# A Mamba layer, its feed-forward net and eight experts on eight cores: epsilon folded into the aggregate, the last norm by halves, two more split down projections, and all queues laid out anew

## The chip, the cores and the metric

The kernel runs on the 8 NeuronCores of one Trainium2 chip. Each core computes two of the 16 sequences by itself and reads all weights. The time is device microseconds of the slowest core.

## What is computed

Every core has two chunks (sequences) `c` of 256 tokens by 128 features.

```python
xn = layernorm(x)                                    # affine g1, b1 (norm 1)
xi, z = split(xn @ in_proj.T)                        # 256 channels each
xc = silu(conv4(xi) + conv_b)
dt, B, C = split(xc @ x_proj.T)                      # B, C: 16 states
dt = softplus(dt @ dt_proj.T + dt_b);  A = -exp(A_log)
h_t = exp(dt_t * A) * h_{t-1} + dt_t * B_t * xc_t    # 16 scans over 256 steps
y = (sum_n h[n] * C[n] + D * xc) * silu(z)
x1 = x + y @ out_proj.T
x2 = x1 + relu(layernorm(x1) @ w1.T + b1) @ w2.T + b2    # norm 2
x3 = layernorm(x + x2)                               # norm 3
acc = sum over 8 experts of (silu(x3 @ Wg) * (x3 @ Wu)) @ Wd    # Wg, Wu: 128x512
out = layernorm(x3 + acc)                            # norm 4
```

All norms use epsilon 1e-5. Everything is float32 in and out.

## The kernel before

There is one program with five queues (TensorE "PE", VectorE "DVE", ScalarE "ACT", GpSimd "POOL", and SyncE "SP", which issues nearly all DMAs). Each queue runs in its written order; semaphores join them.

**Scans.** Global scan number g is 0 to 15 for chunk 0, 16 to 31 for chunk 1. POOL makes the product u * B of each, `dbx(g)`, called w g in the tables, into one of 8 ring slots (w 0 is made on DVE, and w 1 to w 3 take B from copies; w 4 on take it from `b_rep`, a ring of four, loaded by `load_b`, "b q", for w 2q and w 2q+1). B and C rows reach DRAM by `store_bc(c)`, and "b q" reads them back broadcast to all partitions; b q may be issued when w 2(q-4)+1 is done. ACT makes the decays: `direct` into a bank, or `aside` into SBUF and later `bring` into a bank. DVE does `scan` and `read` (times C, which PE spreads into a bank, "c q"). The tables write chunk 1's scan and read as 0 to 15, so "scan 1" there is g = 17. PE sums chunk 0's slots (`sum_y`); for chunk 1 POOL sums the first twelve (`add n`) and PE adds that sum and the last four (`sum_chain`, `sum 12` to `sum 15`). Then come `gate`, `out_proj`, norm 2, `turn_h`, ffn1/relu/ffn2, norm 3, `turn_x` and the split of x into a high and a low part (`split_x`, called high_x on ACT).

**Experts.** There are 16 pairs p per chunk (two per expert), global number g = 16c + p. PE's `gates(g)` and `ups(g)` each do six fp32r matmuls of 256 columns (w_lo x_hi, w_hi x_hi, w_hi x_lo). ACT's `silu` and DVE's `times` make hm(g). `down(g)` follows two pairs later. Unsplit, it does two fp32 matmuls; for g in SPLITS it does six fp32r ones, for which ACT makes hm_hi and DVE hm_lo of every such pair, and ACT and POOL make wd_hi and wd_lo once per expert (`split_down k`, expert (SPLITS.start//2 + k) % 8). `gates(g)` waits for hm(g-2), `ups(g)` for silu(g-1). ACT does hm_hi(g-1) right behind silu(g), DVE hm_lo(g-1) right behind times(g), both ahead of what the tables place beside g. SPLITS starts at 14 and ends ahead of 30; the last two pairs are computed already transposed (`down_turned`), straight into the layout of norm 4. `w_hi`/`w_lo` are made by ACT (`split_hi e`) and POOL (`split_lo e`) from a staging ring of three experts; "expert e" is its load and waits for split_lo e-3.

**Norms.** DVE does bn_stats and bn_aggr for two blocks of 128 tokens, POOL adds epsilon (`ve`) and raises to the power -0.5 (`rstd`), DVE subtracts and multiplies. Numbers k = 0 to 3 stand for norms 1 to 4; "rsqrt 1 0" is norm 2 of chunk 0.

**Order.** The tables PE_AT, DVE_AT, ACT_AT, POOL_AT and SP_AT give each movable step a place; `placed` sorts them, and each queue has a skeleton (scans of chunk 0, then pairs g) beside which they are set. Only the order within a queue comes of it. `wake(n)` is n small bf16 matmuls on zeros.

Of the kernel before, what the change touches and what calls it, by code (L numbers as in the profile page):

```python
# [42 lines left out]
ACT_AT = {"split_hi 0": -37.9, "copy_in 1": -37.8, "split_hi 1": -36.85, "aside 2": -24.85, "aside 3": -24.3,  # L43
          "split_hi 3": -24.2, "aside 4": -24.1, "aside 5": -23.9, "scale_x": -23.8, "aside 6": -23.55,
# [6 lines left out]
          "turned_h": 13.36, "split_down 3": 13.42, "relu 0": 13.48, "relu 1": 13.54, "relu 2": 14.45,  # L51
          "relu 3": 14.8, "split_down 4": 15.15, "high_x": 15.8, "split_down 5": 16.8, "take_sum": 17.45,
          "split_down 6": 22.8, "split_down 7": 26.8}
POOL_AT = {"w 1": -56.85, "w 2": -55.55, "w 3": -52.267, "w 4": -52.133, "w 5": -51.32, "w 6": -51.24,
# [1200 lines left out]
```

## Time and profile before

| | before |
|---|---|
| runs shown | 154.23 and 170.99 us, median 162.61 |
| profiled execution | 154.76 us |
| its span (slowest core, core 2) | 153.0 us; cores 150.8 to 153.0 |
| busy PE / DVE / ACT / POOL | 92% / 71% / 66% / 61% |
| granted clock by core | 0.991 to 1.000 |

The span runs from the first to the last instruction of a core; the rest of the execution's time, 1.76 us, lies around it. In the profile's rows "PEclk" is the clock granted to PE as a share of 2.4 GHz. Pair 0 starts on PE at 63.93 us, pair 16 at 111.49, and PE's last matmul ends at 148.04.

### The profile page before, as it was taken

The numbers are of one execution on the slowest core, as the hardware profiler recorded it, in microseconds if no ns is written. First come the engines' busy times: TensorE is split into PE (matmuls) and PEld (weight loads), VectorE is DVE, ScalarE is ACT, GpSimd is POOL, SyncE is SP. The second block draws the span as 40 slices with busy tenths as digits, with TensorE's granted clock in tenths as the row PEclk, the third lists the DMA queues.
The fourth block names the chain that finished last, engine by engine and source line by source line (L and its number), as shares of the span: only waits on it lengthen the run. The fifth ranks groups of instructions, "written<-read, shape, count | busy, mean of one in ns | idle before, by whom it ended". The sixth has DMA issues, their size and how long they took to land.

```text
span 153.0 us, 2793 instructions; the slowest of 8 cores (150.8 to 153.0 us)
## 1 busy us (share of the span) xinstructions
PE 140.2 (92%) x936; PEld 118.5 (77%) x936; DVE 108.5 (71%) x194; ACT 100.8 (66%) x195; POOL 94.0 (61%) x90
## 2 busy tenths in 40 slices
PE   7697869879989999999999999999999999999970
PEld 5475738454556969899999986889899999999960
DVE  0466899999997995799988984630675556666731
ACT  5667999999999979883565581136456546465410
POOL 4220368999999999999999999924332003031001
PEclk9999999999999999999999999999999999999998
DMA  5793777955695412766600000000000000000011
GB/s 81 229 289 105 93 79 231 248 151 130 164 159 172 159 51 96 144 171 168 110 0 2 6 0 0 0 0 4 0 0 4 0 0 0 0 4 0 0 36 34
DMA packets 11506, 11.94 MB, mean 78 GB/s; under 512 B 1213, under 2 KB 7397, under 8 KB 11493
## 3 DMA queue, kind: packets, MB, share of 16 engines
q1 hardware_dynamic: 11205, 11.68, 31.0%
q10 hardware_dynamic: 288, 0.09, 0.4%
q8 instruction: 7, 0.11, 0.3%
q14 instruction: 6, 0.05, 0.1%
HBM read 11.45 MB, written 0.33 MB: 77 GB/s over the span
## 4 chain that ended last, share of the span: by engine, by line
PE 53%; DMA 15%; POOL 13%; DVE 9%; issue 6%; ACT 1%; POOLq 1%; SPq 1%; DVEq 0%
DMA b_rep<-bc_dram 12%; PE ps_f L520 7%; PE ps_d L477 6%; POOL slots L1133 6%; PE ps_d L481 6%; PE ps_d L478 6%; PE ps_c L481 3%; PE ps_c L477 3%; PE ps_c L478 3%; PE ps_f L518 3%; PE ps_f L516 3%; PE ps_f L517 2%; PE ps_y L440 2%; DMA xf<-x 2%; DVE xn L879 2%
## 5 line engine op out<-in xcount | busy, mean ns | idle before, releaser
L1133 POOL TENSOR_TENSOR slots<-u,b_rep 128x512 f32<-128x512 f32 x31 | 39.1, 1293 | 10.7 <-DVE b_rep L944 8.6
L951 DVE TENSOR_TENSOR_SCAN slots<-ps_d,slots 128x512 f32<-128x512 f32 (+1 forms) x33 | 38.4, 1181 | 1.5 <-POOL slots L1133 0.9
L1164 POOL TENSOR_TENSOR wd_lo<-w_down,wd_hi 128x512 fp32r<-128x512 f32 x8 | 10.8, 1356 | 24.0 <-ACT wd_hi L746 24.0
L477 PE MATMUL ps_d<-x_hi,w_lo 128*128 128x256 f32 x84 | 24.8, 296 | 0.0
L752 ACT ACTIVATE sg<-ps_d 128x512 f32<-128x512 f32 x21 | 12.5, 596 | 18.3 <-PE ps_d L481 18.3
L481 PE MATMUL ps_d<-x_lo,w_hi 128*128 128x256 f32 x84 | 23.4, 279 | 0.0
L478 PE MATMUL ps_d<-x_hi,w_hi 128*128 128x256 f32 x84 | 23.4, 278 | 0.0
L1011 DVE TENSOR_TENSOR hm<-sg,ps_d 128x512 f32<-128x512 f32 x21 | 14.3, 680 | 8.8 <-PE ps_d L481 7.2
L1158 POOL TENSOR_TENSOR w_lo<-w_stage,w_hi 128x1024 fp32r<-128x1024 f32 x8 | 19.1, 2384 | 0.0
L427 PE MATMUL ps_y<-slots,ident 128*128 128x512 f32 x30 | 15.2, 606 | 1.8 <-DVE slots L960 1.8
L477 PEld LDWEIGHTS ps_d<-x_hi,w_lo 128*128 128x128 f32 x84 | 15.8, 188 | 0.4 <-issue 0.3
L960 DVE TENSOR_TENSOR slots<-slots,ps_c 128x512 f32<-128x512 f32 x25 | 16.1, 671 | 0.0
L478 PEld LDWEIGHTS ps_d<-x_hi,w_hi 128*128 128x128 f32 x84 | 15.8, 188 | 0.2
L481 PEld LDWEIGHTS ps_d<-x_lo,w_hi 128*128 128x128 f32 x84 | 15.8, 188 | 0.0
L1142 POOL TENSOR_TENSOR chain<-chain,slots 128x512 f32<-128x512 f32 x12 | 15.5, 1291 | 0.3
L752 ACT ACTIVATE sg<-ps_c 128x512 f32<-128x512 f32 x11 | 6.6, 596 | 13.0 <-PE ps_c L481 13.0
L698 ACT ACTIVATE ps_d<-dt,a_neg 128x255 f32<-128x255 f32 x36 | 14.9, 461 | 0.0
L520 PE MATMUL ps_f<-hm,w_down 128*128 128x256 f32 x56 | 14.3, 378 | 0.0
L1115 POOL TENSOR_SCALAR ve<-mv 128x2 f32<-128x2 f32 x8 | 1.8, 223 | 19.2 <-DVE mv L873 19.2
L477 PE MATMUL ps_c<-x_hi,w_lo 128*128 128x256 f32 x44 | 13.0, 296 | 0.0
L481 PE MATMUL ps_c<-x_lo,w_hi 128*128 128x256 f32 x44 | 12.4, 281 | 0.0
L478 PE MATMUL ps_c<-x_hi,w_hi 128*128 128x256 f32 x44 | 12.2, 278 | 0.0
(175 smaller groups left out, 335.8 us busy)
## 6 DMA issues: line engine op xcount, KB each, us to landing
b_rep<-bc_dram SPq DMA_DIRECT2D x14, 256.0 KB, 6.1
w_stage<-wg SPq DMA_DIRECT2D x8, 256.0 KB, 3.3
w_stage<-wu SPq DMA_DIRECT2D x8, 256.0 KB, 4.6
w_down<-wd SPq DMA_DIRECT2D x8, 256.0 KB, 6.6
w_sb<-w SPq DMA_DIRECT2D x2, 256.0 KB, 7.2
xf<-x SPq DMA_DIRECT2D x2, 128.0 KB, 4.3
win_sb<-win SPq DMA_DIRECT2D x1, 256.0 KB, 5.0
...
```

Source lines behind the costliest of these rows:

```text
L427: mm(ps_y[:, :], ident[:, :], slot(n), start=False, stop=False).then_inc(y_summed, 1)
L477: mm(dst[:, tile(i)], w_lo[:, e, part, f], x_hi[:, c, :], start=True, stop=False)
L478: mm(dst[:, tile(i)], w_hi[:, e, part, f], x_hi[:, c, :], start=False, stop=False)
L481: last = mm(dst[:, tile(i)], w_hi[:, e, part, f], x_lo[:, c, :], start=False, stop=True)
L520: last = mm(acc, w_down[:, e, f], hm[:, p % 2, t], start=False, stop=stop)
L698: last = fn(dst[:, t, 1:L], dt[:, c, t * L + 1:(t + 1) * L], ACT.Exp, scale=a_neg[:, t, n:n + 1])
L752: fn(sg[:, p % 2, :], gate_bank(g)[:, :], ACT.Silu).then_inc(silu_ready, 1)
L951: nc.vector.tensor_tensor_scan(slot(g)[:, at], decay(g)[:, at], slot(g)[:, at], 0.0, ALU.mult, ALU.add).then_inc(scanned, 1)
L960: tt(both(slot(g)), both(slot(g)), twice(bank[:, tile(n % 2)]), ALU.mult).then_inc(read_out, 1)
L1133: tt(both(slot(g)), both(u[:, c, :]), twice(b_rep[:, q % B_RING, tile(g % 2)]), ALU.mult).then_inc(w_ready, 1)
L1142: tt(chain[:, :], chain[:, :], slot(NS + n), ALU.add).then_inc(chained, 1)
L1158: tt(w_lo[:, e, :, :], w_stage[:, e % STAGE_RING, :, :], w_hi[:, e, :, :].bitcast(F32), ALU.subtract).then_inc(w_lo_made, 1)
```

## The change

1. **Epsilon.** `stats` has nine columns per block. The last three are set once at the start to a count of 0, a mean of 0 and a sum of squares of 128 * 1e-5, so that bn_aggr over nine columns gives the variance plus epsilon. `ve` goes, and POOL raises bn_aggr's output itself.
2. **Last norm by halves.** `down_turned` puts tokens 0 to 127 into ps_y and 128 to 255 into ps_c[0], finishes the first half first, and signals each. DVE does stats and aggregate of each half as it comes, POOL one power per half, and there are two stores of 64 KB for one of 128 KB.
3. **Splits.** SPLITS starts at 12, so that down 12 and down 13 are split too. The first split expert is 6, the next 7, then 0 to 5.
4. **Orders.** All five tables are new. Wakes: 27 for 24 ahead of the transpose of norm 3 of chunk 0; none around turn_x (7 and 6 before). In many steps the order of two waits is swapped.

```diff
-    SPLITS = range(PAIRS - 2, NCH * PAIRS - 2)
+    SPLITS = range(PAIRS - 4, NCH * PAIRS - 2)
...
-        stats = sb("stats", [P, 4, NCH, NJ, 6])
+        stats = sb("stats", [P, 4, NCH, NJ, 9])
...
+                for j in range(NJ):
+                    for i in range(2):
+                        last = mm(dst[j][:, blk(j)], hm[:, p % 2, i * L + j * P:i * L + (j + 1) * P],
+                                  w_down[:, e, blk(2 * half + i)], start=(p == PAIRS - 2 and i == 0),
+                                  stop=(p == PAIRS - 1 and i == 1))
+                    if p == PAIRS - 1 or j == NJ - 1:
+                        last.then_inc(down_done, 1)
...
                     if name == "turn_x":
-                        wake(7, ps_c[0])
                         turn23(2, 1, ps_d[1])
-                        wake(6, ps_c[0])
...
-            wake(24, ps_m)
+            wake(27, ps_m)
             turn23(2, 0, ps_e[2])
...
+            def last_norm(j, src):
+                dve.wait_ge(down_done, NCH * PAIRS + j)
+                nc.vector.bn_stats(stats[:, 3, 1, j, 0:6], src[:, blk(j)]).then_inc(ln_steps[3], 1)
+                dve.wait_ge(ln_steps[3], 2 + j)
+                nc.vector.bn_aggr(mv[:, 3, 1, j, :], stats[:, 3, 1, j, :]).then_inc(ln_var[3], 1)
+
+            def last_norm_end(j, src):
+                dve.wait_ge(ln_rstd[3], 2 + j)
+                ts(res[:, 1, j, :], src[:, blk(j)], mv[:, 3, 1, j, 0:1], rstd[:, 3, 1, j:j + 1],
+                   ALU.subtract, ALU.mult).then_inc(res_ready, 1)
...
+            counts = stats.rearrange("p k c j s -> p (k c j) s")
+            nc.vector.memset(counts[:, :, 6:8], 0.0).then_inc(eps_set, 1)
+            nc.vector.memset(counts[:, :, 8:9], DM * EPS).then_inc(eps_set, 1)
...
                 pool.wait_ge(ln_var[k], c + 1)
-                nc.gpsimd.tensor_scalar(ve[:, k, c, :], mv[:, k, c, :, 1], EPS, None, ALU.add).then_inc(ln_eps[k], 1)
-                pool.wait_ge(ln_eps[k], c + 1)
-                tt(rstd[:, k, c, :], ve[:, k, c, :], minus_half[:, :], ALU.pow).then_inc(ln_rstd[k], 1)
+                tt(rstd[:, k, c, :], mv[:, k, c, :, 1], minus_half[:, :], ALU.pow).then_inc(ln_rstd[k], 1)
```

The orders that result, where they matter (a bare number is a pair):

```
POOL before: w 1..6, add_bias, w 7 8, split_lo 0, w 9..11, split_lo 1, w 12..18, split_lo 2, w 19 20, rsqrt 1 0,
             w 21, add 0, split_lo 3, add 1, w 22, rsqrt 2 0, ... w 30, add 9..11, w 31, split_lo 6
POOL after:  add_bias, w 1..6, split_lo 0, w 7..10, split_lo 1, w 11..16, split_lo 2, w 17..21, rsqrt 1 0,
             w 22, add 0..2, w 23, rsqrt 2 0, ... add 10, w 30, add 11, split_lo 6, w 31
SP before:   down 0, store_bc 0, down 1, b 2..5, down 2, tail_weights, b 6, down 3, b 7, store_bc 1, expert 3, b 8,
             expert 4, b 9, down 4, b 10 11, ...
SP after:    store_bc 0, b 2, down 0 1, b 3..7, tail_weights, down 2, store_bc 1, down 3, b 8 9, down 4, b 10..12,
             expert 3, ...
DVE before:  ... read 15, gate 0 1, times12, norm2, norm2_end, times13, norm3, times14, norm3_end, split_x
DVE after:   ... read 15, gate 0, times11, gate 1, norm2, times12, norm2_end, times13, norm3, times14, norm3_end, split_x
ACT before:  silu13, turned_h, split_down 3, relu 0 1, silu14, relu 2 3, silu15
ACT after:   silu13, turned_h, relu 0 1, split_down 3, relu 2, silu14, relu 3, silu15
PE before:   gates11, ups11, down9, sum_chain, sum 12..14, gates12, ups12, sum 15, down10, out_proj; turn_y at pair 28
PE after:    gates11, sum_chain, ups11, sum 12 13, down9, sum 14, gates12, sum 15, ups12, down10, out_proj; turn_y at 18
```

DVE's order from scan 0 to gate 1 of chunk 0 is the same before and after, and so is what follows up to norm2_end: scan 16, norm2, read 16, scan 17, norm2_end.

## Rows read from the trace of the kernel before

**Rows 1.** Windows: us, then busy us (instructions) of each engine, PEclk, DMA share, GB/s

```profile
17.75:49.05 31.30, 27.97 (x119) 17.13 (x118) 29.93 (x39) 30.52 (x62) 29.11 (x23) 1.00 0.75 171
111.49:145.63 34.14, 34.14 (x292) 34.14 (x293) 22.50 (x40) 19.31 (x35) 5.48 (x6) 1.00 0.00 1
```

**Rows 2.** Timeline of POOL, norm 1 of chunk 0: start, duration, instruction, [idle before]

```profile
4.99 0.22 POOL L1115 TENSOR_SCALAR ve<-mv 128x2 f32<-128x2 f32 x1 [2.32 <-DVE mv L873]
5.29 0.72 POOL L1117 TENSOR_TENSOR rstd<-ve,minus_half 128x2 f32<-128x2 f32 x1
```

**Rows 3.** Timelines of POOL and DVE, 23 to 30 us

```profile
23.42 3.75 POOL L1133 TENSOR_TENSOR slots<-u,b_rep 128x512 f32<-128x512 f32 x3 [1.74 <-DMA b_rep<-bc_dram]
27.11 1.43 POOL L1148 TENSOR_TENSOR xb<-xf,b_rows 128x256 f32<-128x256 f32 x2
...
29.87 1.22 DVE L951 TENSOR_TENSOR_SCAN slots<-ps_d,slots 128x512 f32<-128x512 f32 x1 [0.30 <-POOL slots L1133]
```

**Rows 4.** Tile b_rep, its 14 loads: from issue to landing

```profile
DMA to landing us min/median/max: 4.2/6.1/7.4
```

**Rows 5.** Timelines of DVE and POOL, norm 2 of chunk 0

```profile
51.35 0.25 DVE L873 BATCH_NORM_AGGREGATE mv<-stats 128x2 f32<-128x6 f32 x2
...
53.77 0.73 DVE L879 TENSOR_SCALAR xn<-ps_d,mv,rstd 128x128 f32<-128x128 f32 x2 [0.47 <-POOL rstd L1117]
...
52.69 0.25 POOL L1115 TENSOR_SCALAR ve<-mv 128x2 f32<-128x2 f32 x1
```

**Rows 6.** Timeline of PE, the wakes behind the feed-forward stretch

```profile
59.95 2.78 PE L350 MATMUL ps_f<-idle 128*128 128x256 bf16 x24
```

**Rows 7.** Timelines of POOL and PE, end of chunk 1's scans

```profile
90.87 2.37 POOL L1158 TENSOR_TENSOR w_lo<-w_stage,w_hi 128x1024 fp32r<-128x1024 f32 x1
...
95.67 1.02 PE L440 MATMUL ps_y<-slots,ident 128*128 128x512 f32 x2
```

**Rows 8.** An unsplit down (from the chain) and the start and end of a split one (PE's timeline)

```profile
80.59 0.86 PE ps_f L520 x4
...
115.17 0.28 PE L516 MATMUL ps_f<-hm_hi,wd_hi 128*128 128x256 f32 x1
...
115.89 0.28 PE L477 MATMUL ps_c<-x_hi,w_lo 128*128 128x256 f32 x1
```

**Rows 9.** The chain ahead of turn_h; timelines of ACT and DVE, change of chunk

```profile
100.91 0.20 issue
...
104.15 0.59 ACT L752 ACTIVATE sg<-ps_d 128x512 f32<-128x512 f32 x1
...
105.50 0.47 ACT L732 ACTIVATE tap_diag<-ps_y,par 128x256 f32<-128x256 f32 x1
...
108.43 0.65 DVE L1011 TENSOR_TENSOR hm<-sg,ps_d 128x512 f32<-128x512 f32 x1
109.72 0.60 DVE L879 TENSOR_SCALAR xn<-x,mv,rstd 128x128 f32<-128x128 f32 x2 [0.64 <-POOL rstd L1117]
```

**Rows 10.** Timelines of DVE and POOL, the last norm

```profile
148.06 0.49 DVE L869 BATCH_NORM_STATS2 stats<-ps_y 128x6 f32<-128x128 f32 x2 [2.21 <-PE ps_y L531]
148.59 0.25 DVE L873 BATCH_NORM_AGGREGATE mv<-stats 128x2 f32<-128x6 f32 x2
149.97 0.73 DVE L879 TENSOR_SCALAR xn<-ps_y,mv,rstd 128x128 f32<-128x128 f32 x2 [1.14 <-POOL rstd L1117]
...
149.23 0.71 POOL L1117 TENSOR_TENSOR rstd<-ve,minus_half 128x2 f32<-128x2 f32 x1
```

**Rows 11.** Tile bc_raw, the two stores of B and C: from issue to landing

```profile
DMA to landing us min/median/max: 1.5/1.5/1.5
```

**Rows 12.** The page's DMA issues: engine, count, KB each, median us to landing

```profile
w_sb<-w SPq DMA_DIRECT2D x2, 256.0 KB, 7.2
```

**Rows 13.** Windows around 20 us, columns as in rows 1

```profile
19.00:20.70 1.70, 0.43 (x2) 0.03 (x1) 1.70 (x3) 1.61 (x5) 1.52 (x2) 1.00 1.01 48
20.70:24.00 3.30, 3.27 (x15) 2.16 (x16) 3.30 (x4) 3.30 (x8) 1.56 (x2) 1.00 0.82 201
```

More of the change, by code:

```diff
@@ L25 @@
 PACKED = _at
-PE_AT = {"c 2": -39.2, "conv 1": -38.55, "c 3": -38.2, "z 1": -37.85, "x_proj 1": -36.85, "c 4": -35.85,
[3 rows of a table removed]
+PE_AT = {"c 2": -39.85, "conv 1": -39.55, "c 3": -39.2, "z 1": -38.2, "x_proj 1": -37.55, "c 4": -36.267,
[3 rows of a table added]
          "ffn1 1": 14.5, "ffn1 2": 14.657, "ffn1 3": 14.714, "ffn2 0": 14.771, "ffn2 1": 14.829, "ffn2 2": 14.886,
[1 row of a table removed]
-DVE_AT = {"split_bc 1": -36.55, "dt_x 1": -34.2, "scan 0": -8.2, "read 0": -7.85, "scan 1": -7.55, "scan 2": -6.85,
[7 rows of a table removed]
-ACT_AT = {"split_hi 0": -37.9, "copy_in 1": -37.8, "split_hi 1": -36.85, "aside 2": -24.85, "aside 3": -24.3,
-          "split_hi 3": -24.2, "aside 4": -24.1, "aside 5": -23.9, "scale_x": -23.8, "aside 6": -23.55,
[6 rows of a table removed]
[L51 to L54, printed above, removed]
[11 rows of a table removed]
-SP_AT = {"down 0": 0.8, "store_bc 0": 1.45, "down 1": 2.4, "b 2": 2.5, "b 3": 2.733, "b 4": 2.867, "b 5": 4.15,
[4 rows of a table removed]
[1 row of a table added]
+DVE_AT = {"split_bc 1": -36.55, "dt_x 1": -34.85, "scan 0": -8.55, "read 0": -7.85, "scan 1": -7.2, "read 1": -6.2,
[7 rows of a table added]
+ACT_AT = {"copy_in 1": -37.55, "split_hi 0": -34.267, "split_hi 1": -34.133, "aside 2": -24.55, "aside 3": -24.2,
+          "aside 4": -23.85, "aside 5": -23.3, "aside 6": -23.2, "aside 7": -23.1, "scale_x": -22.925,
[6 rows of a table added]
+          "split_down 2": 12.8, "turned_h": 13.4, "relu 0": 13.5, "relu 1": 13.7, "split_down 3": 13.8,
+          "relu 2": 13.9, "relu 3": 14.45, "split_down 4": 15.4, "high_x": 15.5, "split_down 5": 16.8,
+          "take_sum": 17.8, "split_down 6": 19.8, "split_down 7": 23.45}
+POOL_AT = {"add_bias": -71.2, "w 1": -65.85, "w 2": -61.55, "w 3": -59.55, "w 4": -58.2, "w 5": -57.85, "w 6": -46.9,
[11 rows of a table added]
+SP_AT = {"store_bc 0": 1.4, "b 2": 1.5, "down 0": 4.45, "down 1": 6.375, "b 3": 6.45, "b 4": 6.525, "b 5": 6.8,
[4 rows of a table added]
 def placed(table, start, end):
@@ L201, in build @@
         ln_var = [sem(f"ln_var{k}") for k in range(4)]
-        ln_eps = [sem(f"ln_eps{k}") for k in range(4)]
         ln_rstd = [sem(f"ln_rstd{k}") for k in range(4)]
@@ L310, in store, with store_half @@
                 sp.dma_start(out[c, :, :].rearrange("(j p) d -> p j d", p=P), res[:, c, :, :]).then_inc(stored, DMA)
+            def store_half(j):
+                sp.wait_ge(res_ready, 2 + j)
+                sp.dma_start(out[1, blk(j), :], res[:, 1, j, :]).then_inc(stored, DMA)
             for c in range(NCH):
@@ L333, in _ @@
                     sp.dma_start(w2_sb[:, :, :], w2.rearrange("(k p) n -> p k n", p=P)).then_inc(tailw_loaded, DMA)
-            for c in range(NCH):
-                store(c)
-            sp.wait_ge(stored, DMA * NCH)
+            store(0)
+            for j in range(NJ):
+                store_half(j)
+            sp.wait_ge(stored, DMA * (1 + NJ))
         @block.tensor
@@ L487, in gates @@
                 pe.wait_ge(w_hi_made, p // 2 + 1)
+                since(pe, hm_ready, g - 1)
                 if p == 0:
                     pe.wait_ge(x_hi_ready, c + 1)
-                since(pe, hm_ready, g - 1)
                 project(g, 0, gate_bank(g), gates_full)
@@ L507, in down @@
                 if split:
+                    pe.wait_ge(wd_lo_made, split_turn(e) + 1)
                     pe.wait_ge(hm_lo_ready, g - SPLITS.start + 1)
[L509 removed]
                 else:
+                    pe.wait_ge(wd_loaded[e], DMA)
                     pe.wait_ge(hm_ready, g + 1)
[L512 removed]
                 for i in range(2):
@@ L525, in down_turned @@
                     pe.wait_ge(res_ready, 1)
-                pe.wait_ge(hm_ready, PAIRS + p + 1)
                 e, half = divmod(p, 2)
                 pe.wait_ge(wd_loaded[e], DMA)
-                for i in range(2):
-                    for j in range(NJ):
-                        last = mm(dst[:, blk(j)], hm[:, p % 2, i * L + j * P:i * L + (j + 1) * P],
-                                  w_down[:, e, blk(2 * half + i)], start=(p == PAIRS - 2 and i == 0 and j == 0),
-                                  stop=(p == PAIRS - 1 and i == 1 and j == NJ - 1))
-                last.then_inc(down_done, 1)
+                pe.wait_ge(hm_ready, PAIRS + p + 1)
+                for j in range(NJ):
+                    for i in range(2):
[4 more added lines that the diff above has]
+                        last.then_inc(down_done, 1)
             def add_turned(dst):
@@ L538, in add_turned @@
                 for j in range(NJ):
-                    mm(dst[:, blk(j)], yT[:, blk(j)], ident[:, :], start=False, stop=False)
+                    mm(dst[j][:, blk(j)], yT[:, blk(j)], ident[:, :], start=False, stop=False)
             def turn4(dst):
@@ L648, in evac1 @@
             def evac1(c, src):
+                act.wait_ge(par_loaded, DMA)
                 act.wait_ge(turned[0], c + 1)
-                act.wait_ge(par_loaded, DMA)
                 fn(xnT[:, c, TAPS - 1:], src[:, 0:L], ACT.Identity, scale=col("g1"), bias=col("b1")).then_inc(xnT_ready, 1)
@@ L729, in relu @@
             def relu(c, f, src):
+                since(act, ffn2_done, c)
                 act.wait_ge(ffn1_done, FFT * c + f + 1)
-                since(act, ffn2_done, c)
                 fn(fh[:, f, :], src[:, 0:L], ACT.Relu, bias=col("ffn_b1", f)).then_inc(fh_ready, 1)
@@ L868, in ln_stats @@
                 for j in range(NJ):
-                    last = nc.vector.bn_stats(stats[:, k, c, j, :], src[:, blk(j)])
+                    last = nc.vector.bn_stats(stats[:, k, c, j, 0:6], src[:, blk(j)])
                 last.then_inc(ln_steps[k], 1)
+                if k == 0 and c == 0:
+                    dve.wait_ge(eps_set, 2)
                 dve.wait_ge(ln_steps[k], c + 1)
@@ L890, in evac1 @@
             def evac1(c, src):
+                dve.wait_ge(par_loaded, DMA)
                 dve.wait_ge(turned[0], c + 1)
-                dve.wait_ge(par_loaded, DMA)
                 ts(xnT[:, c, TAPS - 1:], src[:, 0:L], col("g1"), col("b1"), ALU.mult, ALU.add).then_inc(xnT_ready, 1)
@@ L1105, in _ @@
                 beside(g, g + 1)
-            norm4(1, ps_y)
-            norm4_end(1, ps_y)
+            for j in range(NJ):
+                last_norm(j, (ps_y, ps_c[0])[j])
+            for j in range(NJ):
+                last_norm_end(j, (ps_y, ps_c[0])[j])
         @block.gpsimd
@@ L1200, in _ @@
             rsqrt(3, 0)
-            rsqrt(3, 1)
+            for j in range(NJ):
+                pool.wait_ge(ln_var[3], 2 + j)
+                tt(rstd[:, 3, 1, j:j + 1], mv[:, 3, 1, j, 1:2], minus_half[:, j:j + 1], ALU.pow).then_inc(ln_rstd[3], 1)
 def kernel(L0_attn_x, L0_attn_in_proj_w, L0_attn_conv_w, L0_attn_conv_b, L0_attn_x_proj_w, L0_attn_dt_proj_w,
```

39 lines of the change are left out of this document (17 added, 22 removed), and 64 rows, old and new, of tables (ACT_AT, DVE_AT, PE_AT, POOL_AT).

## The prediction

> **What bounds the kernel now.** I read the page's busy shares first, then the busy time by stage, then the timelines of DVE, POOL, ACT, PE and SP across each seam between stages. PE is busy 92% of the span, but the average hides three regimes. From 17.75 to 49.05 us the scans of chunk 0 fill DVE: 29.93 of 31.30 us [rows 1]. From the first expert pair at 63.93 us PE is the bound: in the stretch of chunk 1 it is busy 34.14 of 34.14 us [rows 1]. Between the two, and at the change of chunk (101 to 111 us), one serial path of norms, transposes and matmuls decides, and there an engine that is "off the path" matters because its queue is in order. So the sum is made of seams: what moves the start of pair 0, what moves the start of pair 16, what PE itself no longer does, and the tail.
>
> **The opening and DVE's stage.** Epsilon comes out of bn_aggr, so in each norm one POOL instruction goes. In the first norm `ve` starts at 4.99 and the power at 5.29 [rows 2]: 0.30 us, instruction and hop, and nothing covers it, since PE, ACT and DVE all wait for that norm. Every later start up to the first scan follows it. The three extra columns of the aggregate I price at nothing (two of today's take 0.25 us in all), the two extra memsets lie in DVE's wait for x. Term: -0.30.
>
> In DVE's stage I find one wait on another engine, 0.30 us for a POOL product at 29.87 [rows 3]. POOL is late there because it sat 1.74 us until 23.42 for the first broadcast row pair (b 2), and because `add_bias` runs in its saturated stretch for 1.4 us [rows 3]. The change puts add_bias ahead of w 1, where POOL is idle, and issues b 2 right behind the store of B and C, ahead of down 0 and down 1. Such loads take 4.2 to 7.4 us, 6.1 in the median [rows 4]; b 2, behind down 1, took 7.2. Issued at about 15.5 it lands between 19.7 and 22.9, by the median at 21.6; POOL asks for it at 21.4. So POOL reaches w 7 one to three us earlier and DVE's wait goes. Term: -0.30. DVE's own queue in this stage is unchanged, so no more can come from it.
>
> **The seam before pair 0.** rsqrt of norm 2 starts only at 52.69, although its variance was there at 51.6: POOL was working off w 19 and w 20 [rows 5]. DVE, after scan 1, then waits 0.47 us for it [rows 5]. In the new order POOL does w 1 to w 21 at 1.25 each (three take 3.75 [rows 3]) and three split_lo at 2.33 from 17.2 on, with the one wait of 0.45 behind w 1 left: it arrives at about 51.0, with w 21 done as well; rstd is there by 51.8, and DVE comes out of scan 1 at 52.7. Term: -0.47, all of the wait and no more, because scan 1 still stands ahead of norm2_end. From there the path is turn, hT, ten fp32 groups on PE back to back up to 59.95 [rows 6], which keep their length. For norm 3 POOL now has w 22, w 23 and add 0 to 2 (five of 1.25, 6.3 us) behind rsqrt 1 and must be free at 59.8; it is, as long as it is no more than about 1 us late. There scan 4 on DVE, 1.2 us like every scan [rows 3], stands between the aggregate and norm3_end, so the 0.30 us saved on POOL is worth nothing at this norm. The wakes ahead of the turn rise from 24 to 27, 0.32 us more of PE, against a path that gets no shorter (24 take 2.78 [rows 6]): I charge +0.10. The many waits whose order is swapped (the late one now last) I take at -0.10, bounds 0 and -0.3: a hop in the chain costs 0.02 to 0.2 us. Start of pair 0: -1.07, with bounds from -0.3 to -1.4.
>
> **Chunk 0's pairs.** PE's queue is the same but for small exchanges; each wait it meets must already be met. The tightest I find: POOL now runs split_lo 6 ahead of w 31, so w 31 ends at 91.4 instead of 90.9, where split_lo 6 starts now and runs 2.37 [rows 7], scan 15 and read 15 at 93.2, and PE, 1 us early, wants sum 15 at 93.9: it stood at 95.67 [rows 7], and now comes ahead of ups 12, 0.7 us earlier in PE's queue. Slack 0.7 us. split_hi 6 on ACT must wait for expert 6, which is loaded only after split_lo 3, ahead of silu 5; reckoned the same way it leaves ups 6 about as much. Term: 0, bound +0.8.
>
> **The splits.** An unsplit down projection takes 0.86 us of PE; the six fp32r matmuls of a split one take 0.72 (115.17 to 115.89) [rows 8]. Two more pairs: -0.28 of PE. Neither adds a weight split (there are eight before and after; only all are due two pairs, 4.3 us, earlier, and ACT and POOL are idle enough there), but each adds a hm_hi on ACT and a hm_lo on DVE. For pair 12 the DVE step fits into idle time. Pair 13 is another matter: hm_hi(13) stands on ACT behind silu 14, ahead of relu 3; hm_lo(13) stands on DVE behind times 14 and ahead of norm3_end.
>
> **The change of chunk.** Gained: PE's wait of 0.20 for the norm ahead of turn_h [rows 9] goes with `ve` (-0.20), down 12 gives -0.14. Lost: relu 3 ran at 105.50 with silu 14 (0.59 us from 104.15) done [rows 9]; now silu 14 and hm_hi 13 stand ahead of it, it starts about 1.1 us later, and ffn2 3 wants it 0.7 to 0.8 later than it ran: +0.35. At norm3 the power would end 0.30 us earlier, but DVE now does times 14 (108.43, 0.65) and then hm_lo (0.6) and is free at 109.68, where norm3_end started at 109.72 [rows 9]: 0. PE loses the seven wakes ahead of turn_x and stalls instead, because down 13 must wait for hm_lo 13; its 0.72 us end when the turn is due: 0, and the 0.14 of that split is not seen. The six wakes behind the turn cost only what x_lo allows: -0.05. Sum: -0.05, bounds -0.6 (relu 3 in time) and +0.8. From pair 16 on PE runs as before; turn_y moves ahead by ten pairs at the same price, and finds yT ready.
>
> **The tail.** Now: PE ends at 148.04, two stats from 148.06, two aggregates from 148.59, ve, the power at 149.23 (0.71), two normalisations 149.97 to 150.70, the store [rows 10]. New: PE finishes half 0 0.45 us before its end; its stats and aggregate (half of 0.49 and of 0.25 [rows 10], each with a hop) end at 148.08, its power runs from 148.17. Half 1 has its variance at 148.55. What a power over one column costs no row shows. Bounds: 0.71, as for two columns, and 0.36. With 0.71 the second waits for the first and ends at 149.60; with 0.36 at 149.0. Then one normalisation of 0.36 instead of two: 149.98 or 149.4, against 150.70: -0.7 to -1.3. A POOL instruction that only adds takes 0.22 for the same two columns [rows 2], so at least 0.2 of the power is likely fixed; I take 0.55, which gives -0.95. The last store is half the size; 0 to -0.2, taken as 0.
>
> **Sum.** -0.30 -0.30 -0.47 +0.10 -0.10 -0.05 -0.95 = -2.07 us. The profiled execution took 154.76 us (span 153.0); that gives 152.7 and a span of 150.9. The median of the two runs shown, 162.61, lies between 154.23 and 170.99; the profiled one agrees with the lower, and I forecast for such an execution.
>
> **Rivals.**
> (a) Slower: the second store of B and C. tail_weights (three loads) and down 2 now stand on SP behind b 7, which waits for w 7, so they are issued from about 28.8, just ahead of store_bc 1 at 32.9; b 8 follows only when that store has landed. Before, the store met a nearly empty queue and landed in 1.5 us [rows 11]. If it queues behind the weights, which themselves took 7.2 us to land [rows 12], it lands at 40.1, b 8 (issued 40.6, 6.1 us [rows 4]) at 46.7, and POOL, in order, is 5.5 us late at w 16 (due at 41.2); rsqrt of norm 2 starts at 56.5, its power ends at 57.2, and norm2_end comes 3.5 us later than the 53.77 of before instead of 1.07 earlier: 154.76 + 2.5 = 157.3. It makes the kernel slower once the store takes some 4.7 us, and costs nothing up to 2.7. By volume, 0.9 MB at the 201 GB/s seen with the queue full [rows 13], the weights and b 7 are through between 34.5 and 36, 1.6 to 3.1 us after its issue, which speaks against it. The Trainium skill, "DMA: Bandwidth & Descriptors", section on queues, rings and completion order, says that each engine takes the descriptors of a ring in order; by that the 32 KB store does wait for all that was issued ahead of it, and the outcome hangs on their volume alone.
> (b) b 2 is slow by itself, not through down 1: while it moved, the DMA engines gave 48 GB/s [rows 13]. Then it lands near 23, POOL gains only add_bias, and the rsqrt order (w 23 and add 2 for split_lo 3) eats that: the start of pair 0 gains 0.3 to 0.4; 153.3.
> (c) All covers hold and the late terms come out at their good ends: -1.4 -0.5 -1.3 = -3.2; 151.5.
> (d) PE's stall of 1.2 us near 107, where wakes stood, lets its clock fall. A pair at half the clock costs 2.1 us more, so one such pair cancels the change and two make it slower (156.9). Against it: PE had 0.43 us of work in the 1.70 us from 19.00 and the granted clock stayed 1.00 there and after [rows 13]. The Trainium skill, "TensorE: Matmul & The Clock Gate", Part 1, has the clock halve after an idle window; the trace shows gaps of this size without that.
>
> **How the numbers follow.** Forecast 0.51, (a) 0.12, (b) 0.16, (c) 0.15, (d) 0.03, anything else 0.03. Two per cent, 3.1 us, is about what a measurement tells from no change. Over 2% faster needs all of (c): 0.16. Over 2% slower is the worse half of (a), two pairs of (d), and the rest: 0.08. Within: 0.76. The range runs from a little under (c), 151.0, to where (a) begins to cost, 155.3.
>
> **What the next profile would show.** No `ve` line; POOL's first DMA wait under 0.5 us; x at norm2_end without a POOL wait; gates 0 at about 62.9; the six L516 to L518 matmuls for pairs 12 and 13, the second behind a PE gap of about 1 us; gates 16 at about 110.3; last matmul to last normalisation 1.7 us instead of 2.66. A POOL wait for b 8, PE gaps between 64 and 97 us, or a clock under 1.00 behind 107 us would make it wrong.

## The result, and the profile after

| | before | after |
|---|---|---|
| median of the runs on the same chip | 154.24 us | 158.17 us (the lowest 156.33) |
| ratio, 95% interval | 1 | 1.0225, 1.0187 to 1.0262 |
| profiled execution | 154.76 us | 157.69 us |
| spans of the cores | 150.8 to 153.0 us | 150.8 to 155.9 us |
| granted clock by core | 0.991 to 1.000 | 0.978 to 1.000 |

The change makes the kernel slower by 1.9 to 2.6 per cent. Executions in which a whole die ran at a lower clock (here 170.20 and 172.84 us of after and 170.99 of before) are left out of every ratio and count in this document; beside the runs m1, n7, n8 and n9 below the kernel before had no other executions, so they have no ratio. I had forecast 152.7 us and 151.0 to 155.3, so both the sign and the range are wrong.

Look at the cores first. Spans and clocks of four of them, after:

```profile
core 1: 154.6 us, clock 1.000
...
core 4: 155.9 us, clock 0.978
core 5: 151.2 us, clock 0.996
...
core 7: 150.8 us, clock 0.997
```

My sum gave a span of 150.9 us for the slowest core. Cores 5 and 7 have 151.2 and 150.8, but that is no gain: the fastest core of before had 150.8 already. The others are late in two ways, core 1 at full clock and core 4 at a lower one. The time of the kernel is that of its slowest core; before, all eight lay within 2.2 us, now they lie within 5.1.

**Core 1: the second store of B and C.** Timelines of SP, POOL and DVE, the landings of tile bc_raw and of down 2, and two windows (columns as in rows 1), after, core 1:

```profile
31.95 1.23 SPq L291 DMA_DIRECT2D w_down<-wd  x1
33.88 0.45 SPq L296 DMA_DIRECT2D bc_dram<-bc_raw  x1
39.74 0.37 SPq L291 DMA_DIRECT2D w_down<-wd  x1
40.15 0.97 SPq L302 DMA_DIRECT2D b_rep<-bc_dram  x2
...
46.32 1.27 POOL L1148 TENSOR_TENSOR slots<-u,b_rep 128x512 f32<-128x512 f32 x1 [4.06 <-issue]
56.02 0.70 POOL L1132 TENSOR_TENSOR rstd<-mv,minus_half 128x2 f32<-128x2 f32 x1
...
56.75 0.73 DVE L882 TENSOR_SCALAR xn<-ps_d,mv,rstd 128x128 f32<-128x128 f32 x2 [3.03 <-POOL rstd L1132]
...
DMA to landing us min/median/max: 1.5/3.7/5.8
...
w_down<-wd SPq DMA_DIRECT2D x1, 256.0 KB, 7.6
...
30.00:32.00 2.00, 2.00 (x9) 1.04 (x7) 1.79 (x3) 1.97 (x3) 2.00 (x3) 1.00 0.07 8
32.00:34.00 2.00, 0.76 (x5) 0.35 (x3) 1.90 (x6) 2.00 (x6) 2.00 (x3) 1.00 0.69 89
```

The second store, issued at 33.88, took 5.8 us, where both took 1.5 before [rows 11]. Down 2, issued ahead of it at 31.95, took 7.6: both landed at 39.6 to 39.7. Only then does SP go on to down 3 and b 8. POOL stands 4.06 us at w 16 until 46.32; the row names no releaser ("issue"), but b 8, issued at 40.2, landed at 46.2. POOL's power for norm 2 starts at 56.02 (on core 2 of before that norm started on POOL at 52.69, [rows 5]), DVE waits 3.03 us for it, and pair 0 starts at 66.6 us. On the eight cores the store took 5.5, 5.8, 5.1, 3.9, 4.8, 3.2, 5.4 and 4.0 us.

**Core 4: PE's clock.** Windows of after, core 4, columns as in rows 1, with the POOL and PE rows that stand ahead of the first and the second fall:

```profile
26.68 1.26 POOL L1148 TENSOR_TENSOR slots<-u,b_rep 128x512 f32<-128x512 f32 x1 [2.51 <-DMA b_rep<-bc_dram]
35.37 0.36 PE L398 MATMUL ps_f<-bc,dtw_hi 104*128 104x256 f32 x1 [2.94 <-DVE bc_raw L931]
...
32.00:34.00 2.00, 0.43 (x3) 0.19 (x1) 2.00 (x4) 2.00 (x6) 2.00 (x3) 1.00 0.05 9
34.00:36.00 2.00, 0.63 (x5) 0.66 (x6) 1.90 (x4) 0.73 (x2) 2.00 (x2) 1.00 0.72 119
36.00:38.00 2.00, 2.00 (x4) 0.79 (x3) 2.00 (x3) 1.47 (x3) 2.00 (x2) 0.57 1.03 328
38.00:40.00 2.00, 2.00 (x5) 0.86 (x3) 2.00 (x4) 1.97 (x4) 2.00 (x3) 0.57 0.52 151
...
112.40 0.36 PE L518 MATMUL ps_f<-hm_hi,wd_hi 128*128 128x256 f32 x1 [1.25 <-DVE hm_lo L1021]
114.14 0.36 PE L480 MATMUL ps_d<-x_hi,w_lo 128*128 128x256 f32 x1 [0.57 <-ACT x_hi L737]
...
116.00:118.00 2.00, 2.00 (x11) 2.00 (x11) 1.07 (x2) 1.25 (x3) 0.67 (x1) 0.50 0.00 0
```

B 3 is now issued behind down 0 and down 1. On this core POOL waits 2.51 us for it, DVE comes late, PE has 1.06 us of work in 4, and its clock falls to the 1.2 GHz level for most of 36 to 40 us. The gate, and with it pair 0, comes 3.7 us later than on core 7 (52.22 against 48.51). At the change of chunk PE waits 1.25 us for hm_lo 13 and 0.57 us for x_hi, and its clock falls again. Core 7 has nearly the same two waits and keeps its clock:

```profile
108.69 0.36 PE L518 MATMUL ps_f<-hm_hi,wd_hi 128*128 128x256 f32 x1 [1.29 <-DVE hm_lo L1021]
110.42 0.36 PE L480 MATMUL ps_d<-x_hi,w_lo 128*128 128x256 f32 x1 [0.56 <-ACT x_hi L737]
...
110.00:114.00 4.00, 3.58 (x28) 3.49 (x29) 2.91 (x5) 2.09 (x5) 1.21 (x2) 1.00 0.00 0
```

**The tail**, after, core 7, against [rows 10]: last matmuls, stats, the two powers, last normalisation.

```profile
146.45 0.61 PE L533 MATMUL ps_c<-w_down,hm 128*128 128x128 f32 x4
146.65 0.30 DVE L1032 BATCH_NORM_STATS2 stats<-ps_y 128x6 f32<-128x128 f32 x1 [1.72 <-PE ps_y L533]
147.26 1.06 POOL L1218 TENSOR_TENSOR rstd<-mv,minus_half 128x1 f32<-128x1 f32 x2 [8.57 <-DVE mv L1034]
148.36 0.41 DVE L1038 TENSOR_SCALAR xn<-ps_c,mv,rstd 128x128 f32<-128x128 f32 x1
```

From PE's end at 147.06 to 148.77 it is 1.71 us, on every core.

### The profile page after: what moved, and what is told of

It reads as the page before. It is cut to its first block, busy times and chain, and to the rows that moved or that the text cites. A ratio compares the mean times of both kernels' runs of the same rounds, so it can differ in the third digit from the quotient of the medians.

```text
span 155.9 us, 2786 instructions; the slowest of 8 cores (150.8 to 155.9 us)
## 1 busy us (share of the span) xinstructions
PE 141.1 (90%) x930; PEld 120.0 (77%) x930; DVE 110.9 (71%) x198; ACT 102.4 (66%) x197; POOL 92.4 (59%) x83
## 4 chain that ended last, share of the span: by engine, by line
PE 73%; DVE 8%; DMA 8%; POOL 4%; issue 3%; ACT 2%; POOLq 0%; DVEq 0%; ACTq 0%
PE ps_y L430 7%; PE ps_f L522 7%; PE ps_d L480 6%; PE ps_d L484 6%; PE ps_d L481 6%; DMA b_rep<-bc_dram 5%; PE ps_f L353 4%; PE ps_c L484 3%; PE ps_c L480 3%; PE ps_c L481 3%; PE ps_f L518 3%; PE ps_f L519 3%; PE ps_f L520 3%; PE ps_y L443 2%; PE ps_y L353 2%
## 5 line engine op out<-in xcount | busy, mean ns | idle before, releaser
L480 PE MATMUL ps_d<-x_hi,w_lo 128*128 128x256 f32 x84 | 25.8, 307 | 0.6 <-ACT x_hi L737 0.6
L430 PE MATMUL ps_y<-slots,ident 128*128 128x512 f32 x30 | 16.6, 659 | 1.2 <-DVE slots L963 1.2
L1132 POOL TENSOR_TENSOR rstd<-mv,minus_half 128x2 f32<-128x2 f32 x7 | 4.9, 703 | 15.6 <-DVE mv L876 15.5
L480 PE MATMUL ps_c<-x_hi,w_lo 128*128 128x256 f32 x44 | 13.7, 310 | 0.0
L1021 DVE TENSOR_TENSOR hm_lo<-hm,hm_hi 128x512 fp32r<-128x512 f32 x18 | 13.3, 737 | 0.0
```

What stands on the lines that cost most here:

```text
L430: mm(ps_y[:, :], ident[:, :], slot(n), start=False, stop=False).then_inc(y_summed, 1)
L480: mm(dst[:, tile(i)], w_lo[:, e, part, f], x_hi[:, c, :], start=True, stop=False)
```

## The experiments

Two theories stood against each other. S: the second store, queued behind bulk loads, makes b 8, POOL and norm 2 late. C: PE's clock falls behind stretches in which it lacks work. Eighteen runs followed. "Low clock" counts, over all executions kept, the cores whose mean granted clock was under 0.990; one fall of 3 to 4 us brings a core there. In the executions of the kernel before that the ratios of the added runs use, 3 of 352 cores were that low.

| run | median us | ratio (95%) | low clock |
|---|---|---|---|
| after | 158.17 | 1.0225 (1.0187 to 1.0262) | 36 of 80 |
| e1_store_first | 158.16 | 1.0241 (1.0188 to 1.0294) | 18 of 32 |
| e2_b3_early | 156.84 | 1.0037 (0.9944 to 1.0131) | 14 of 32 |
| e3_both | 155.67 | 0.9993 (0.9899 to 1.0087) | 7 of 32 |
| e4_both_wakes | 155.97 | 1.0106 (1.0076 to 1.0137) | 2 of 32 |
| w1_wakes_only | 157.93 | 1.0212 (1.0166 to 1.0258) | 11 of 32 |
| h1_order_wakes | 155.66 | 1.0100 (1.0061 to 1.0138) | 2 of 32 |
| n1_norms_only | 151.83 | 0.9835 (0.9813 to 0.9856) | 0 of 32 |
| nw_no_wakes | 154.62 | 1.0023 (0.9998 to 1.0048) | 9 of 80 |
| n2_splits | 153.15 | 0.9920 (0.9894 to 0.9945) | 0 of 48 |
| n3_splits_nowakes | 153.39 | 0.9939 (0.9915 to 0.9963) | 20 of 80 |
| nt_weights_late | 156.55 | 1.0137 (1.0083 to 1.0192) | 21 of 32 |
| n5_b2_first | 151.56 | 0.9819 (0.9797 to 0.9841) | 1 of 24 |
| n5_again | 151.60 | 0.9823 (0.9795 to 0.9850) | 0 of 48 |
| m1_down3_behind | 154.38 | none | 1 of 24 |
| n8_new_pool | 154.73 | none | 1 of 32 |
| n7_b3_early | 151.5 and 151.84 | none | 0 of 16 |
| f1_fixed_no_splits | 153.38 | 0.9917 (0.9885 to 0.9948) | 5 of 96 |

The medians are over all executions; for m1, n7 and n8 they are over those kept, and are set against the 154.3 us that the kernel before took beside the other runs; n9 has no time at all.

The ratios of e2, e3 and f1 flatter them. They rest on the fastest two of four, two of four and eight of twelve executions, and the ones left out (for e2 157.95 and 158.75 us) are long mostly by falls of the clock, which belong to what is being measured. The means over all their executions give 1.015, 1.006 and 0.995; for after, the same reckoning changes nothing (1.0226).

**The changed kernel, mended from outside.** First the order of SP alone.

```diff
 e1:  ... b 7,
-     tail_weights, down 2,
      store_bc 1, down 3, b 8, b 9,
+     tail_weights, down 2,
      down 4 ...
 e2:  store_bc 0, b 2,
+     b 3,
      down 0, down 1,
-     b 3,
 e3:  both.   e4:  both, and wake(7) ahead of turn_x, wake(6) behind it
 w1:  the wakes alone
```

> The changed kernel, but SP issues the three tail weights and down 2 behind b 9 instead of ahead of the second store of B and C. Theory S (the store queued behind bulk loads is what costs): the store lands in 1.5 to 2.5 us on every core instead of 3.2 to 5.8, POOL's wait at w 16 goes from up to 4.1 us to under 1, cores 0, 1 and 6 fall from 153.0 to 154.6 us to under 152, and the ratio to before goes from 1.0225 to about 1.00 to 1.01. Theory C (PE's clock falls, first after the starved stretch near 34 us that the late b 3 makes, then at the change of chunk): the slowest core still shows a granted clock of 0.975 to 0.990 and the ratio stays at 1.015 to 1.02.

The store landed in 1.5 us on all cores again, and nothing was gained. POOL still waited 1.7 to 3.3 us at w 16 on six cores, for b 8. The slowest core's clock, 0.978, is as theory C has it; but b 8 is late without a late store, which neither theory had. Tile bc_raw and POOL, e1, core 3:

```profile
DMA to landing us min/median/max: 1.5/1.5/1.5
...
45.88 1.27 POOL L1148 TENSOR_TENSOR slots<-u,b_rep 128x512 f32<-128x512 f32 x1 [3.31 <-issue]
```

> The changed kernel, but SP issues b 3 right behind b 2, ahead of down 0 and down 1. Theory S: the second store is untouched, the ratio stays at 1.015 to 1.022, the delayed cores still start pair 0 some 3 us late. Theory C: POOL's wait at w 6 (up to 2.5 us) and DVE's at w 7 (up to 2.3) go, PE is no longer starved between 32 and 36 us, no core shows half clock at 36 to 40 us, and the ratio falls to about 1.01.

No core of the profiled execution fell near 36 us, as theory C has it; but the four executions took 154.15 to 158.75 us, by how many cores fell elsewhere, 1.015 of before in the mean.

> The changed kernel with both edits of SP's order: b 3 behind b 2, the tail weights and down 2 behind b 9. If the two delays ahead of pair 0 are all that is wrong, all cores run as the undisturbed core did (span 150.8 to 151.2), so about 152.8 us against 154.2, a ratio of 0.990. If the clock falls at the change of chunk as well (the stall where the wakes stood), one or two cores of each execution show a clock under 0.990 and the ratio stays between 1.00 and 1.01.

The second branch, by the mean of all four (1.006): 153.47 and 155.04 us in the executions with no core under 0.990, 156.3 in the two with two and five such cores. In the profiled execution five of the eight cores show half clock between 110 and 116 us.

> As the run with both edits of SP's order, with the seven wakes ahead of turn_x and the six behind it put back. If the clock falls for want of them, no core drops to half clock behind 108 us and the slowest core comes down by 1.5 to 2 us in executions that had such a drop, to a ratio of about 0.99. If the clock is not at issue there, the six wakes behind the turn cost what they cost before, 0 to 0.3 us, and the ratio is the same as without them or 0.002 higher.

No core falls in the profile, as theory C has it (2 of 32 over all executions). The time does not follow: six cores still wait at w 16 (2.30 us on core 5, below), and the wakes now stand in the queue behind the stall of down 13: turn_h to turn_x takes 10.25 us, 9.48 without them.

> The changed kernel with the seven wakes ahead of turn_x and the six behind it put back, and nothing else. Theory C (clock falls at the change of chunk on one to three cores of each execution): no core shows half clock between 108 and 118 us any more, cores with a granted clock of 0.975 become 0.987, and the ratio falls from 1.0225 to about 1.010 to 1.014; what stays is the late store and the fall near 36 us. If the wakes do nothing for the clock, the ratio stays at 1.022.

Half right. No fall behind 108 us is left in the profiled execution, but five of its cores fell at 35 to 38 or at 56 to 63 us, and the ratio did not move.

**Which part gains, which loses: built up from the kernel before.**

> The kernel before with two parts of the change alone: epsilon in the aggregate and the last norm by halves; orders, wakes and splits as before. My terms: 0.30 in the opening, 0.20 ahead of turn_h, 0.95 in the tail, and 0.30 of rsqrt 1 ahead of pair 0: 1.5 to 1.75 us, 152.7 us, a ratio of 0.989 to 0.990. A rival, that POOL's later order gives these back, would give 0.995 to 1.000.

More than forecast: 151.83 us, 0.9835, 2.5 us. All cores lie between 148.6 and 150.3 us. So the norms gain, and the rest of the change loses 0.039, 6 us.

```diff
 nt, on top of n1 (SP):  ... b 5,
-     down 2, tail_weights,
      b 6, down 3, b 7,
+     tail_weights, down 2,
      store_bc 1, expert 3, b 8 ...
```

> The kernel before with epsilon and the halves (0.9835), orders of before, but SP issues the tail weights and down 2 right ahead of the second store of B and C. Theory S: the store lands in 3 to 6 us instead of 1.5, b 8 comes that much later, some cores wait 2 to 4 us at w 16, the clock falls behind it on one or two of them, and the ratio is 1.00 to 1.015. If the store passes the weights, the ratio stays at 0.984.

Theory S, at its upper end: +0.030, 4.7 us, from moving four loads past three. Tile bc_raw, POOL, PE and windows of core 2 of this run show the whole chain:

```profile
DMA to landing us min/median/max: 1.5/3.7/5.9
...
46.59 3.75 POOL L1150 TENSOR_TENSOR slots<-u,b_rep 128x512 f32<-128x512 f32 x3 [3.21 <-DMA b_rep<-bc_dram]
55.06 0.71 POOL L1134 TENSOR_TENSOR rstd<-mv,minus_half 128x2 f32<-128x2 f32 x1
...
56.59 0.69 PE L344 MATMUL ps_d<-ident,xn 128*128 128x128 f32 x2 [3.15 <-DVE xn L882]
...
54.00:56.00 2.00, 0.00 (x0) 0.00 (x0) 0.20 (x1) 0.00 (x0) 2.00 (x3) 0.92 0.83 261
56.00:58.00 2.00, 1.42 (x7) 1.10 (x8) 2.00 (x4) 0.69 (x2) 2.00 (x2) 0.50 0.43 45
58.00:60.00 2.00, 2.00 (x8) 1.63 (x6) 1.46 (x2) 0.93 (x3) 2.00 (x2) 0.50 0.14 56
```

Store late, b 8 late, POOL late, norm 2 late; PE stands 3.15 us, and then does the feed-forward net at half clock. The delay is paid twice: pair 0 starts at 67.9 us here, at 62.2 on core 2 of n1.

```diff
 n2, on n1:  SPLITS = range(PAIRS - 4, ...) for range(PAIRS - 2, ...)
 n3, on n2:  no wake(7), wake(6) around turn_x
 nw, on the kernel before:  the same wakes out
```

> The kernel before with epsilon in the aggregate and the last norm by halves (0.9835 of before), and now also down 12 and down 13 split; orders and wakes of before. If the split itself is what lost at the change of chunk, PE waits about 1.2 us for hm_lo 13 here too, turn_h to turn_x grows from 8.56 us to about 9.2, and the ratio is 0.987 to 0.990, clock near 1.00 thanks to the wakes. If only the new orders lost there (relu 3 behind silu 14), it stays at 0.982 to 0.984.

The split loses by itself: +0.0085, 1.3 us, with orders and wakes of before. Turn_h to turn_x takes 9.60 us where it took 8.56, and PE, core 0 of n2, waits ahead of down 13, whose wakes and transpose then follow:

```profile
107.90 0.39 PE L516 MATMUL ps_f<-hm_hi,wd_hi 128*128 128x256 f32 x1 [1.08 <-DVE hm_lo L1020]
...
108.71 0.94 PE L350 MATMUL ps_c<-idle 128*128 128x256 bf16 x7
109.48 0.38 PE L344 MATMUL ps_d<-ident,xn 128*128 128x128 f32 x2
```

> The same with the 13 wakes around turn_x taken out. If the stall of down 13 together with the missing wakes lets the clock fall, one to four cores of an execution show half clock for some 4 us behind 108 us, the slowest core takes about 2 us more than in the run with the wakes, and the ratio is 0.998 to 1.003. If the stall does not matter, it is within 0.003 of the run with wakes, as it was without the splits (1.0023 against 1).

A quarter of the cores fall and take 151.5 us in the mean; those that don't take 149.8, 0.85 less than with the wakes. The two effects nearly cancel, so the ratio came out below what I gave. Windows of core 2 and core 3, one execution, the same instructions and the same waits ahead:

```profile
110.00:112.00 2.00, 2.00 (x11) 2.00 (x10) 0.82 (x3) 1.46 (x3) 0.00 (x0) 0.50 0.00 0
...
110.00:112.00 2.00, 2.00 (x19) 2.00 (x18) 1.60 (x4) 1.54 (x3) 0.00 (x0) 1.00 0.00 0
```

> The kernel before without the 13 wakes around turn_x, nothing else changed. Theory C: PE stands idle about 0.8 us ahead of turn_x and 0.6 behind it, its granted clock falls to half behind it on one or two cores of an execution, those cores take about 2 us longer, and the ratio is 1.005 to 1.012. If the stall of down 13 is needed on top, no core falls and the ratio is 0.998 to 1.000.

Between the two: 9 of 80 cores fall without the wakes and without the stall, and take 153.4 us in the mean against 152.1. With the stall as well it is 20 of 80 (n3), with stall and wakes 0 of 48 (n2): the stall and the missing wakes together make it common.

```diff
 n5, on n1:  POOL: add_bias first.  SP: store_bc 0, b 2, down 0, down 1, b 3 ...
 n7, on n5:  SP: store_bc 0, b 2, b 3, down 0, down 1 ...
 n9, on n5:  DVE: norm2_end ahead of scan 1; wake(10, ps_m) for wake(17, ps_m)
```

> The kernel before with epsilon and the halves (0.9835), with add_bias as POOL's first step and SP's start as store_bc 0, b 2, down 0, down 1, b 3, rest as before. My term of 0.30 for DVE's wait at w 7 would show as a ratio of 0.9815. Its rival, b 3 late behind down 0 and down 1, gives POOL a wait of 0.5 to 2.5 us at w 6, PE an empty stretch near 34 us, half clock on some cores at 36 us, and 0.985 to 1.00.

The ratio went from 0.9835 to 0.9819, which fits the term of 0.30, but the intervals overlap, so the term isn't shown. The rival's loss did not come: the waits for b 3 are 0.3 to 0.7 us.

> The kernel with epsilon, the halves, add_bias first and b 2 first (0.9819 of before), with b 3 right behind b 2 as well, ahead of down 0 and down 1. If the waits of 0.3 to 0.7 us for b 3 at w 6 matter, they go and the ratio falls by 0.001 to 0.002; if two broadcast loads side by side only slow each other, w 4 waits over 1 us for b 2 instead, and the ratio is the same or 0.001 higher.

The same time as n5 (151.5 and 151.84). Waits of up to 1.85 us for b 2 take the place of those for b 3.

> The kernel with epsilon, the halves, add_bias first and b 2 first (0.9819 of before), with norm2_end ahead of scan 1 on DVE and 10 wakes for 17 behind out_proj. The reciprocal root is ready 0.83 us before DVE comes out of scan 1. If that path is the bound, pair 0 starts 0.6 to 0.8 us earlier and the ratio is 0.977; if ACT is (its exponentials run to 59.7 us and the table load to 61.0, x_hi follows 0.15 later), no more than 0.15 us comes of it, and fewer wakes may cost clock: 0.981 to 0.985.

No time, as said above; but in the profiled execution no clock fell before 70 us, so the seam ahead of pair 0 can be read. On cores 0 and 1 norm2_end starts 3.39 us behind the gate instead of 4.18 (n5), but pair 0 still 14.11 and 14.04 us behind it, where n5 has 14.22. PE and ACT of core 0:

```profile
52.09 0.38 PE L344 MATMUL ps_d<-ident,xn 128*128 128x128 f32 x2
...
51.57 1.70 ACT L699 ACTIVATE dA<-dt,a_neg 128x255 f32<-128x255 f32 x4
53.16 0.56 ACT L728 ACTIVATE hT<-ps_d,par 128x256 f32<-128x256 f32 x1
59.87 1.28 ACT L852 ACT_TABLE_LOAD   x1
61.31 0.39 ACT L737 ACTIVATE x_hi<-ps_d 128x256 fp32r<-128x256 f32 x1 [0.15 <-PE ps_d L344]
```

The transpose is through at 52.47, but ACT is at its exponentials until 53.2 and takes hT only then: 0.7 of the 0.8 us gained are lost there. So ACT bounds this seam, as the rival had it, at hT; its table load ends 0.16 us ahead of x_hi, which then waits for PE's transpose (0.15) and not for ACT.

**Why b 8 stays late once the store is in time.**

```diff
 h1:  SP: store_bc 0, b 2, b 3, down 0, down 1, then before's order up to b 12 (expert 3 ahead of b 8); wakes
 m1, on e4 (f1 is m1 with SPLITS from PAIRS - 2 on again):  ... store_bc 1,
-     down 3,
      b 8, b 9, tail_weights, down 2,
+     down 3,
 n8, on n1:  POOL's whole order of the changed kernel
```

> The changed kernel with the wakes around turn_x and an order of SP that is new at the start (store_bc 0, b 2, b 3, down 0, down 1) and then that of the kernel before up to b 12 (down 2 and the tail weights behind b 5, expert 3 and not down 3 ahead of b 8). If b 8 is late because down 3, whose rows are short, stands ahead of it on the ring, POOL's wait at w 16 (1.4 to 2.4 us on six cores in the run with both edits and wakes) goes to zero, all cores start pair 0 within 62 to 63.5 us, and the kernel takes 152.5 to 153.0 us, a ratio of 0.985 to 0.992. If b 8 is late for another reason (cores taking the same rows at the same time), the wait stays over 1 us and the ratio is 1.00 to 1.01.

Four cores have no wait at w 16 now, four still wait 0.9 to 2.0 us. The executions took 154.3 to 156.3 us: the rival's figure.

> The changed kernel with b 3 behind b 2, the tail weights and down 2 behind b 9, the 13 wakes around turn_x put back (1.0106 of before so far), and now down 3 behind b 9 too, so that b 8 is the next transfer after the second store. Theory R (what stands ahead of b 8 on the ring makes it late): POOL's wait at w 16, 1.4 to 2.4 us on six of eight cores, goes under 0.5 us on all, and the ratio falls to 0.995 to 1.000. Rival P (POOL asks for b 8 one to two us earlier than in the old order, while such a load takes 5 to 8 us from an issue that the second store fixes): the wait stays at 1 to 2 us, and the ratio at 1.005 to 1.01.

Theory R. POOL of e4, core 5, and of m1, core 4:

```profile
36.05 6.19 POOL L1150 TENSOR_TENSOR slots<-u,b_rep 128x512 f32<-128x512 f32 x5
44.54 1.28 POOL L1150 TENSOR_TENSOR slots<-u,b_rep 128x512 f32<-128x512 f32 x1 [2.30 <-issue]
```

```profile
36.17 7.41 POOL L1150 TENSOR_TENSOR slots<-u,b_rep 128x512 f32<-128x512 f32 x6
```

With nothing ahead of b 8, w 16 runs through on all eight cores, and 154.3 to 156.2 us is what is left, a little above what I expected. In e4 down 3 stood ahead of b 8: on core 5 it took 6.2 us to land and b 8 took 8.6, on core 0, which did not wait, 2.8 and 4.2. But on core 3 down 3 took 2.7 and b 8 still 8.3; why b 8 is late there is not shown, only that it isn't once down 3 is gone (3.1 to 5.5 us in m1).

> The kernel before with epsilon and the halves (0.9835 of before), with POOL's whole order of the changed kernel (SP's order is that of before up to b 12, behind it down 5, b 13, down 6, b 14, b 15, down 7 and the last two experts, as POOL's new order wants it). Theory P (POOL's new order by itself loses: w 16 asked for earlier, and w 21 ahead of rsqrt 1, so that any wait for b 8 reaches norm 2): waits of 1 to 2 us at w 16 on several cores, rsqrt 1 late by up to as much, the ratio 0.988 to 0.995. If the order is harmless once SP's is right: 0.982 to 0.985.

About 154.7 us against 151.8. Waits of 0.4 to 1.4 us at w 16 on seven cores, as theory P has it, but also a wait of PE of 1.55 us near 90 us for DVE, which still has the old order. So this run does not price POOL's order alone; it shows that it doesn't fit the other old queues.

> The changed kernel with SP's order mended as in m1_down3_behind (nothing ahead of b 8 behind the second store, b 3 behind b 2), the 13 wakes put back, and now without the split of down 12 and down 13. If what remains of the loss is the stall of down 13 for hm_lo 13 (turn_h to turn_x took 10.25 us with stall and wakes, 8.56 without the splits), it goes: from 154.3 us to 152.5 to 152.9, a ratio of 0.988 to 0.991. If the new orders of ACT and DVE lose by themselves there, 0.995 or more stays.

153.38 us, 0.9917 (0.995 over all twelve), which lies between the branches. The seam itself decides: turn_h to turn_x is back at 8.57 us, and pair 0 to pair 16 takes 46.9 us, 48.5 in m1, so the split with its stall was 1.6 us of the remainder, and the new orders of ACT and DVE lose nothing there. What is left against n5 lies ahead of pair 0, which starts at 61.9 to 63.8 us; on core 4 POOL waits 1.87 us at w 20 for b 10, behind the weights that were moved there.

> The best version so far again, in more rounds: the kernel before with epsilon in the aggregate, the last norm by halves, add_bias as POOL's first step and b 2 ahead of down 0 and down 1. It should give its 0.982 again, 151.5 us, under the kernel with epsilon and halves alone (151.8) and at least 0.5 per cent under the changed kernel without its splits.

0.9823 again. The parts that gain, with the orders of before but for two steps, are 2.7 us under the kernel before and 6.6 under the changed one.

## Why the prediction was wrong, by its own steps

**The step that failed** is the term of nothing that the sum has for b 8 at w 16: rival (a) was dismissed with 0.12. Its mechanism was right. It had POOL 5.5 us late at w 16 for a store that takes 7.2 us, which makes 4.1 for one of 5.8, and core 1 shows 4.06. What failed is the size of the landing. I let 0.9 MB pass at the 201 GB/s of [rows 13] from the moment of issue, which gave 1.6 to 3.1 us; the queue ahead had hardly begun to move then (8 GB/s from 30 to 32 us, 89 from 32 to 34, on core 1), and down 2 alone took 7.6 us there, 5.7 on core 7. I set the point of no cost at 2.7 us and that of loss at 4.7; all eight cores passed the first and five the second. The Trainium skill, "DMA: Bandwidth & Descriptors", section on queues, rings and completion order, has each engine take a ring's descriptors in order and signal only behind its earlier writes; the trace agrees, the store completing with down 2 within 0.2 us. I had the rule and let an average rate overrule it.

The late store is enough for a loss (nt, +0.030) but it is not the whole of this one. With the store back at 1.5 us (e1), b 8 is still late, with down 3 ahead of it; that has no term in my sum and no rival, and only moving down 3 behind it ended the wait (m1). And (a) by its own price gives some 155.9 us for a landing of 5.8; what lies above that up to 158.2 is the clock and the splits, below.

**The gain ahead of pair 0 (-1.07) did not come either.** I took it from core 2 of before, the slowest: DVE's wait of 0.30 at w 7 is 0.10 on core 3 and nothing on the other six, and its wait of 0.47 for norm 2 is 0.00 to 0.06 on four others. On cores 5 and 7, the ones with the shortest spans, pair 0 starts at 63.20 and 62.65 us after and at 62.81 and 62.74 before. The -0.30 at w 7 assumed that only b 2 mattered. B 3 went behind down 0 and down 1, POOL waited for it instead (up to 2.51 us), and split_lo 0 now stands ahead of w 7; the wait at w 7 grew to 0.46 us on core 7, 0.8 to 0.9 on four cores and 2.3 on core 4. The -0.30 of the opening is not there: from the first stats to the first scan it is 13.6 us on most cores, as before, and 13.9 to 14.1 on three.

**Rival (d) got 0.03** because the clock had survived one gap, a sample of one. In after, 36 of 80 cores are low. The profiled executions show falls at three places: near 36 us (b 3) and at 110 to 118 us (down 13's stall without wakes) in after, at 56 to 63 us (norm 2 late) in e1 and w1. The Trainium skill, "TensorE: Matmul & The Clock Gate", Part 1, says that the window in which activity is judged runs freely, not in step with the kernel; n3's cores 2 and 3, one falling and one not behind the same waits, agree with it.

**The splits.** Forecast -0.28 for both, the stall of down 13 "0". The stall is there (1.2 to 1.3 us), as I had it, but it does not replace the wakes at no loss: pair 0 to pair 16 took 47.4 to 47.7 us before, 46.8 to 47.1 with the norms alone, and 47.7 to 47.8 after. I had priced the gain of norm 3 at 0 because DVE was late with hm_lo 13, without seeing that this lateness was itself a cost of the split. N2 puts it at 1.3 us.

**What held:** the tail, -0.96 for -0.95, with one-column powers of 0.53 to 0.55 us where I took 0.55; relu 3, 0.23 us of PE's wait where I charged 0.35; turn_h without its 0.20. The span of the fastest core, 150.8 for 150.9, is luck: my figure was for the slowest core, and the fastest gained nothing, the tail being spent by the seams and by chunk 1's pairs (pair 16 to PE's last matmul takes 36.6 us on the cores without a fall, 36.3 to 36.5 before). The norm gain I had too small (n1: 2.5 us, forecast for its parts 1.5 to 1.75).
